# Causal attention in a fused four-layer kernel: rotary products in a buffer each, k's product at slot 3, and the output's statistics read from PSUM

**Profile.** How to read it: one execution, slowest core, us unless ns; L and a number is a source line. 1 busy time by engine, 2 the same in 40 slices (tenths; PEclk the granted TensorE clock), 3 DMA queues, 4 the chain that set the end, 5 groups by cost and what they waited for, 6 DMA issues and landing times.

```text
span 1346.1 us, 29476 instructions
## 1 busy us (share of the span) xinstructions
PE 1238.5 (92%) x10276; PEld 741.0 (55%) x10276; DVE 1063.5 (79%) x2973; ACT 849.7 (63%) x1588; POOL 666.3 (49%) x1002
## 2 busy tenths in 40 slices
PE   4999999877889899999999989998999999999996
PEld 2666666655634444444444444443676676676674
DVE  4788886777888899998999989977777777777753
ACT  4556565664468788878888878885544444444443
POOL 3555655666555566666666666554231232232221
PEclk9999999998879999998999999998999999999999
DMA  6100000012324555554555555511000000000000
GB/s 195 32 1 1 1 1 1 3 40 79 101 76 144 155 161 155 166 150 138 154 158 161 157 153 157 168 52 43 9 17 9 9 17 9 8 17 9 9 17 16
DMA packets 79735, 99.24 MB, mean 74 GB/s; under 512 B 11684, under 2 KB 56164, under 8 KB 79588
## 3 DMA queue, kind: packets, MB, share of 16 engines
q1 hardware_dynamic: 79588, 97.36, 24.3%
HBM read 41.69 MB, written 46.66 MB: 66 GB/s over the span
## 4 chain that ended last, share of the span: by engine, by line
PE 58%; DVE 14%; DMA 7%; issue 6%; POOL 6%; ACT 5%; SPq 2%; POOLq 0%; DVEq 0%; ACTq 0%
PE ps L1334 6%; PE ps L1280 5%; PE ps L1889 4%; PE ps L1933 4%; PE ps L1923 4%; PE ps L1913 4%; PE ps L1822 4%; DMA att_stacks<-att_laid_out 4%; PE ps L541 3%; PE ps L1835 3%; ACT att_e L1198 2%; PE ps L1294 2%; PE ps L1395 2%; PE ps L1815 2%; DMA att_prep<-att_prep 2%
## 5 line engine op out<-in xcount | busy, mean ns | idle before, releaser
L1198 ACT ACTIVATE att_e<-ps 128x512 f32<-128x512 f32 x640 | 349.5, 604 | 67.1 <-PE ps L1280 63.1
L1140 POOL TENSOR_SCALAR_AFFINE_SELECT att_e<-att_e 128x512 f32<-128x512 f32 (+1 forms) x320 | 174.3, 546 | 170.1 <-ACT att_e L1198 166.7
L1280 PE MATMUL ps<-att_stacks 50*128 50x384 bf16 (+3 forms) x1024 | 222.6, 310 | 35.9 <-ACT att_e L1198 20.9
L1294 PE MATMUL ps<-att_stacks 48*128 48x384 bf16 (+3 forms) x1024 | 217.5, 310 | 8.7 <-DVE att_top L1013 3.9
L1334 PE MATMUL ps<-att_e,att_v 128*32 128x256 f32 (+2 forms) x2560 | 211.3, 403 | 2.5 <-POOL att_e L1140 0.7
L1280 PEld LDWEIGHTS ps<-att_stacks 50*128 50x128 bf16 x1024 | 66.7, 95 | 217.2 <-issue 108.6
L1010 DVE TENSOR_REDUCE att_top<-ps 128x2 f32<-128x1024 f32 x128 | 155.5, 1217 | 34.5 <-PE ps L1314 32.0
L1012 DVE TENSOR_REDUCE att_top<-ps 128x2 f32<-128x768 f32 x128 | 121.4, 948 | 14.2 <-PE ps L1314 10.8
L1514 DVE TENSOR_REDUCE moe_top<-ps 128x1 f32<-128x512 f32 x128 | 84.3, 680 | 14.1 <-PE ps L1815 14.1
L1314 PEld LDWEIGHTS ps<-att_future_bf 64*128 64x128 bf16 x1280 | 75.5, 98 | 26.0 <-issue 3.2
L1314 PE MATMUL ps<-att_future_bf 64*128 64x128 bf16 (+1 forms) x1280 | 84.1, 208 | 0.0
(11 more groups left out here) (201 smaller groups left out, 2806.6 us busy)
## 6 DMA issues: line engine op xcount, KB each, us to landing
att_stacks<-att_laid_out SPq DMA_DIRECT2D x128, 192.0 KB
att_o_laid<-att_o_groupT SPq DMA_DIRECT2D x64, 256.0 KB, 3.3
att_laid_out<-att_prep SPq DMA_DIRECT2D x32, 384.0 KB, 3.0
att_prep<-att_prep SPq DMA_DIRECT2D x64, 128.0 KB, 2.4
att_laid_out<-att_prep SPq DMA_DIRECT2D x32, 256.0 KB, 3.1
x<-in_x SPq DMA_DIRECT2D x16, 256.0 KB, 3.0
att_laid_out<-att_prep SPq DMA_DIRECT2D x32, 128.0 KB, 2.9
att_o_heads<-att_o_laid SPq DMA_DIRECT2D x16, 256.0 KB, 3.4
```

Of the source, the lines that this page charges most:

```text
L1140: nc.gpsimd.affine_select(blocks, blocks, pattern, ALU.is_ge, 0.0, 0, -1).then_inc(causal_ok, 1)
L1198: nc.scalar.activation(e[:, j, i * N:i * N + N], ps[:, BK_SCORE + i, :], ACT.Exp, scale=DH ** -0.5).then_inc(exp_ok, 1)
L1280: last = nc.tensor.matmul(ps[:, BK_SCORE + i, c:c + N - tile * P], k_stack[rows, u, pair, tile * P:tile * P + P], q_stack[rows, u, pair, t ...
L1294: nc.tensor.matmul(top_bank(n, i)[:, c:c + (qt + 1) * P], q_stack[rows, u, head // 2, qt * P:qt * P + P], k_stack[rows, u, head // 2, 0:(q ...
```

**Starting point.**

- time, median of 3 runs: 1344.54 us (1339.79 to 1345.84)
- the profiled execution: 1347.78 us, span 1346.1 us
- TensorE matmul busy: 1238.5 us (92%)
- VectorE busy: 1063.5 us (79%)
- ScalarE busy: 849.7 us (63%)
- GpSimd busy: 666.3 us (49%)
- mean granted TensorE clock: 0.971

**Task.**

```python
def _forward(x, Wq, Wk, Wv, Wo):
    q = split_heads(x @ Wq.T)
    k = split_heads(x @ Wk.T)
    v = split_heads(x @ Wv.T)
    q = _apply_rope(q)          # t * cos + rot(t) * sin
    k = _apply_rope(k)
    scores = jnp.einsum('bhtd,bhsd->bhts', q, k) * scale
    causal = jnp.triu(jnp.ones((T, T), dtype=bool), k=1)
    scores = jnp.where(causal[None, None], -jnp.inf, scores)
    attn = jax.nn.softmax(scores, axis=-1)
    out = jnp.einsum('bhts,bhsd->bhtd', attn, v)
    out = out.transpose(0, 2, 1, 3).reshape(B, T, N_HEADS * HEAD_DIM)
    return out @ Wo.T

x = x + _layernorm(_L1_attn_ref(_layernorm(x, axis=-1), Wq, Wk, Wv, Wo), axis=-1)
```

**Modification.** Both rotary products and the turned one get a buffer for q and one for k, so k's no longer wait for q's addition. The product with Wk moves from slot 6 to 3, the turning of the late row of maxima from 4 to 6, that of the early row from 14 to 15. The output product's copy to y is gone: VectorE takes statistics from the PSUM bank at slot 10 and normalizes from it at slot 13 in one piece, and the bank is free after that. Several tasks of VectorE, GpSimd, ScalarE and the transfer queue move to other slots.

```diff
-SHARED = ((0, "aT", 2), (1, "q", 2), (4, "top_late", 0), (6, "k", 2), (9, "out", -2), (14, "top_early", 1),
+SHARED = ((0, "aT", 2), (1, "q", 2), (3, "k", 2), (6, "top_late", 0), (9, "out", -2), (15, "top_early", 1),
           (16, "v", 1))
...
-        by_cos, by_sin = space.take([N]), space.take([N])
-        by_sin_turned = space.take([N])
+        by_cos, by_sin = space.take([2, N]), space.take([2, N])
+        by_sin_turned = space.take([2, N])
...
 # outputs_free(pe, s), and use_shared after "out"
-            pe.wait_ge(y_ok, B - 1 + s)
+            pe.wait_ge(z_ok, B - 1 + s)
...
 # transfer queue, step
-                    if live(s):
-                        load_top_row(s, 1, u)
-                    if live(p):
                         load_heads(p)
                     if live(g):
                         turn(g, 1)
                         lay_out(g, 0, 0, u)
                     if live(s):
+                        load_top_row(s, 1, u)
                         store_group(s, 0)
                     if live(g):
-                        for part in range(1, PARTS):
-                            lay_out(g, 0, part, u)
+                        lay_out(g, 0, 1, u)
+                        lay_out(g, 0, 2, u)
                         lay_out(g, 1, 0, u)
...
+                        lay_out(g, 1, 1, u)
                         load_stacks(g, 0, 0, u)
                     if live(s):
                         store_group(s, 1)
                     if live(g):
-                        lay_out(g, 1, 1, u)
                         lay_out(g, 1, 2, u)
...
 # VectorE
-                    upto(dve, full_ok, k)
-                    nc.vector.tensor_tensor(by_cos[:, :], shared, cos[:, :], ALU.mult).then_inc(rope_ok, 1)
+                    upto(dve, full_ok, k - 1)
+                    nc.vector.tensor_tensor(by_cos[:, w, :], shared, cos[:, :], ALU.mult).then_inc(rope_ok, 1)
...
-                    upto(dve, turned_in, TURNED_IN * k)
-                    nc.vector.tensor_tensor(by_sin[:, :], shared, sin[:, :], ALU.mult).then_inc(rope_ok, 1)
+                    upto(dve, turned_in[w], TURNED_IN * g)
+                    nc.vector.tensor_tensor(by_sin[:, w, :], shared, sin[:, :], ALU.mult).then_inc(rope_ok, 1)
...
-                        for w, slot in enumerate((1, 6)):
+                        for w, slot in enumerate((1, 4)):
...
-                        if live(p) and n == 13:
+                        if live(p) and n == 14:
                             invert_sums(p)
-                        if live(m) and n == 10:
+                        if live(m) and n == 12:
                             split_top(m, 0)
+                        if live(done) and n == 10:
+                            dve.wait_ge(out_mm, done + 1)
+                            take_stats(core, ln_y, lambda t: shared_td[:, t, :])
                         if live(done) and n == 11:
-                            dve.wait_ge(y_ok, done + 1)
-                            take_stats(core, ln_y, lambda t: y[:, t, :])
-                        if live(done) and n == 12:
                             aggregate(core, dve, ln_y, done)
-                        if live(done) and n in (16, 17):
+                        if live(done) and n == 13:
                             dve.wait_ge(ln_y.rstd_done, done + 1)
-                            if n == 16:
-                                upto(dve, x_ok, done)
-                            half = normalize(nc, ln_y, lambda t: z[:, t, :], lambda t: y[:, t, :],
-                                             range(2 * (n - 16), 2 * (n - 15)))
-                            half.then_inc(z_ok, 1)
-                        if live(l) and n in (4, 5):
+                            upto(dve, x_ok, done)
+                            normalize(nc, ln_y, lambda t: z[:, t, :], lambda t: shared_td[:, t, :]).then_inc(z_ok, 1)
+                        if live(l) and n in (6, 7):
...
 # GpSimd
+                        if live(done) and n == 12:
+                            take_rstd(core, pool, ln_y, done)
                         if live(g):
-                            for w, slots_of in enumerate(((4, 6, 8), (9, 10, 13))):
+                            for w, slots_of in enumerate(((5, 6, 9), (8, 10, 12))):
...
-                        if live(done) and n == 14:
-                            take_rstd(core, pool, ln_y, done)
...
 # ScalarE
-                        for w, part_slots in enumerate(((6, 8), (10, 13))):
+                        for w, part_slots in enumerate(((6, 8), (9, 11))):
...
-                        if live(s) and n == 4:
+                        if live(s) and n == 6:
                             take_top_rows(s, 1)
...
-                        if live(done) and n == 10:
-                            act.wait_ge(out_mm, done + 1)
-                            upto(act, z_ok, 2 * done)
-                            nc.scalar.copy(y[:, :, :], shared_td).then_inc(y_ok, 1)
-                        if live(m) and n == 14:
+                        if live(m) and n == 15:
                             take_top_rows(m, 0)
...
-                        for t, slot in enumerate((15, 15, 18, 19)):
+                        for t, slot in enumerate((13, 14, 18, 19)):
```

More of the change, by code:

```diff
@@ L784, in causal_attention @@
         future_keys = future_bf[:, 2 * P:4 * P].rearrange("p (k i c) -> p k i c", k=2, i=2)
-        prep, stacks = L.sb("prep", [P, 12 * N]), L.sb("stacks", [P, 2 * NH * N])
+        prep, stacks = L.sb("prep", [P, 15 * N]), L.sb("stacks", [P, 2 * NH * N])
         space = Space(prep)
         a, aT = space.take([T, D]), space.take([2, N])
-        by_cos, by_sin = space.take([N]), space.take([N])
-        by_sin_turned = space.take([N])
+        by_cos, by_sin = space.take([2, N]), space.take([2, N])
+        by_sin_turned = space.take([2, N])
         full, rest = space.take([N]), space.take([N])
@@ L806, in causal_attention @@
         rsums_laid = nc.dram_tensor("att_rsums_laid", [NH, N], F32).ap()
-        y, z = L.sb("y", [P, T, D]), L.sb("z", [P, T, D])
+        z = L.sb("z", [P, T, D])
         ln_x, ln_y = Stats(L, "ln_x", with_shift=True), Stats(L, "ln_y")
@@ L811, in causal_attention @@
                           o_T[:, :].rearrange("p (t d) -> p t d", t=T), gau_x_ok)
-        made, ones_in = L.sem("made"), L.sem("ones_in")
-        v_made = L.sem("v_made")
+        made, filled = L.sem("made"), L.sem("filled")
         a_ok, aT_mm, aT_ok = L.sem("a_ok"), L.sem("aT_mm"), L.sem("aT_ok")
-        qk_mm, turned_in = L.sem("qk_mm"), L.sem("turned_in")
+        qk_mm, turned_in = L.sem("qk_mm"), [L.sem("q_turned_in"), L.sem("k_turned_in")]
         rope_ok, full_ok, rest_ok, part_ok = L.sem("rope_ok"), L.sem("full_ok"), L.sem("rest_ok"), L.sem("part_ok")
@@ L827, in causal_attention @@
         rsums_ok, rsums_out = L.sem("rsums_ok"), L.sem("rsums_out")
-        o_T_ok, out_mm, y_ok, z_ok, x_ok = (L.sem("o_T_ok"), L.sem("out_mm"), L.sem("y_ok"), L.sem("z_ok"),
-                                            L.sem("x_ok"))
+        o_T_ok, out_mm, z_ok, x_ok = L.sem("o_T_ok"), L.sem("out_mm"), L.sem("z_ok"), L.sem("x_ok")
         BK_SCORE, BK_TOP, BK_ATTN, BK_SHARED = 0, 2, 6, 7
@@ L890, in turn @@
                     for to, start in ((0, P // 2), (P // 2, 0)):
-                        sp.dma_start(by_sin_turned[to:to + P // 2, :],
-                                     by_sin[start:start + P // 2, :]).then_inc(turned_in, 16)
+                        sp.dma_start(by_sin_turned[to:to + P // 2, w, :],
+                                     by_sin[start:start + P // 2, w, :]).then_inc(turned_in[w], 16)
                 def lay_out(g, w, part, u):
@@ L997, in _ @@
                     sp.dma_start(k_stack[stack_rows(side, KS, KM), :, :, :].rearrange("r u h n -> r (u h) n"),
-                                 ones[:, :].unsqueeze(1).broadcast_to([2, NH, N])).then_inc(ones_in, 16)
+                                 ones[:, :].unsqueeze(1).broadcast_to([2, NH, N])).then_inc(filled, 16)
                 run_steps(sp, step, FIRST_STEP, 3, 13, B + 1)
@@ L1060, in step @@
                                 rotate_sin(g, w)
-                        if live(p) and n == 13:
+                        if live(p) and n == 14:
                             invert_sums(p)
-                        if live(m) and n == 10:
+                        if live(m) and n == 12:
                             split_top(m, 0)
+                        if live(done) and n == 10:
+                            dve.wait_ge(out_mm, done + 1)
+                            take_stats(core, ln_y, lambda t: shared_td[:, t, :])
                         if live(done) and n == 11:
-                            dve.wait_ge(y_ok, done + 1)
-                            take_stats(core, ln_y, lambda t: y[:, t, :])
-                        if live(done) and n == 12:
                             aggregate(core, dve, ln_y, done)
-                        if live(done) and n in (16, 17):
```

(31 more changed lines are left out.)

**Estimate beforehand.** TensorE and VectorE in lockstep (293 and 288 us busy in 315 us) bound the attention, with 28 us as ceiling. 1.3 us a step, 18 us, less 1 to 2 us at the end gave 1328 us, range 1313 to 1342 us.

**Effect.** Run time went up by 2.5%.

The changed kernel took 1376.99 us in the median of 4 runs (1373.9 to 1381.29), the kernel before 1342.7 us beside it: a ratio of 1.025, 95% interval 1.0219 to 1.0281. It is slower by 34 us, where 1328 us, some 16 us less than before, was forecast.

The account below looks back on a forecast made before the run.

Parts of the forecast that it names:

- the product with Wk, made earlier, would end TensorE's wait of up to 2.9 us a step for late exponentials: Attention steps: k's product three slots earlier gives about 1.7 us more, covering most of ScalarE's 1.97 us wait before the exponentials.
- The step that the prediction read, with 1.97 us: Attention step in the timeline: ScalarE stood 1.97 us for GpSimd's addition of k; TensorE awaited exponentials for 2.85 us.
- 1.3 us of it would reach the step: Attention: 1.3 us gained a step, 18 us over fourteen steps, of a ceiling of 2.0 us a step, 28 us.
- the wait for the stacks (the copies of q and k that the scores read) would shrink: TensorE at the scores: k's last part ends a slot sooner, against a wait of 4.3 us over 9.1 steps.
- the end would lose 1 to 2 us: End of the attention: VectorE waits for GpSimd's rstd inside one piece, costing 1 to 2 us.
- The way to slower that was named: Attention steps: late row's landing and crowded GpSimd add 1.9 us a step, 27 us, ending near 1353 us; slower 0.10.
- A late row of maxima that lands too late for slot 10: Attention: late row turned two slots later; copy, two issues and landing just fit before slot 10; shares the 1.9 us.
- GpSimd crowded in slots 8 to 12: Attention slots 8 to 12: GpSimd crowded, sharing with the late row the 1.9 us of new waits a step.

**Why the prediction was wrong.**

The main cause of the slowdown is the output path that reads PSUM. With that path alone put back (ScalarE's copy to y, statistics and normalization from the copy, GpSimd's rstd at slot 14) the ratio to the kernel before fell from 1.025 to 1.0086: 22 of the 34 us. Some 15 of them lay at the end, where the last two outputs held a bank that the next layer's first matmuls need; in the attention's steps, of 20 slots each, GpSimd's rstd at slot 12 had come ahead of its masks, and with the path back slots 9 to 15 took 11.75 us a step instead of 12.61. With the early row of maxima, its split and the sums' reciprocal put back too, it fell to 1.0019 (1.0005 to 1.0034): another 9 us. What is left of the change then gains nothing: about 2.5 us are lost. That is k's product at slot 3 with buffers of its own, the late row at 6, and several smaller moves (the statistics of x, the parts of q and k, the order of the transfer queue), which were not tested one by one.

**That the product with Wk, made earlier, would end TensorE's wait of up to 2.9 us a step for late exponentials: right for the long wait, wrong in its size and its reason.** The longest such wait fell to 0.7 us, and slot 10 from 2.4 us or more to 1.2 to 1.4. But shorter waits came in other slots: together they fell only from 13.7 to 8.7 us in 315 us, and to 10.9 us with the output path and the early row put back. Nor did ScalarE wait less for GpSimd's addition of k. The step that the prediction read, with 1.97 us, was the longest of ten; their mean was 0.68 us, and 0.89 after the change. What ended the long wait was not tested by itself. It stayed away with the copy of y back at slot 10, so that copy's leaving was not needed; that k's cast now comes a slot earlier, ahead of that copy, may be what did it.

**That 1.3 us of it would reach the step: wrong, and the step of the sum that failed in the attention.** The gain was counted where a wait ends, and the cost where the work goes to was left out. In the one PSUM bank the late row at slot 6 now stands behind VectorE's sine product of k, and TensorE waited 0.58 us a step for it. Slots 3 to 6 grew from 6.48 to 7.5 us in every kernel with k at slot 3 and the late row at 6, 1.04 us a step; the part of it that is not this wait was not traced to one task. Slots 9 to 15 gave 1.16 us with the output path and the early row put back (13.01 to 11.85), but the forecast had no term for most of that: against the steps of the kernel before with the clock at 1.00 (12.15 us in the mean) the gain is 0.3 us, and the other 0.86 us is that the clock no longer fell to 0.50 there, as it had in five of eleven steps. Moving work inside slots 3 to 8 didn't help. With VectorE's sine product ahead of the slot's reduction, TensorE waited for the reduction, and slots 3 to 6 took 7.52 us; with the late row at slot 7, slots 3 to 8 kept their sum of 10.4 us. TensorE and VectorE had 2.4 and 2.9 us a step to spare, and a wait that is taken away at one of them came back under another name.

**That the wait for the stacks (the copies of q and k that the scores read) would shrink since k's last part ends sooner: wrong.** It doubled, from 4.3 to 8.7 us in 315 us, though k's last part did end sooner: 9.6 us before the next step instead of 8.7, in the mean of eleven steps. k's stacks stand behind the early row in a transfer queue that issues in order, and the row had moved a slot later; the stacks were issued 3.6 us before the step's end instead of 4.3. With the row, its split and the reciprocal in their old slots it was 4.8 us, and the wait fell to 1.8 us.

**That the end would lose 1 to 2 us: the term most mis-sized, 14.8 us.** What was counted, VectorE's wait for GpSimd's rstd, is about right: with the bank of the last two outputs released by a copy again, the stretch took 55.8 us instead of 68.6, 2.0 us over the kernel before. What was missed is another waiter: the next layer's first two steps write the same bank, and it came free after the normalization instead of after a 0.58 us copy. TensorE stood 5.0 and 6.3 us, its granted clock fell from 1.00 to 0.50 while it did nothing, and sixteen matmuls behind each wait took 3.78 us instead of 2.05. The Trainium skill, in "TensorE: Matmul & The Clock Gate", section "What's actually happening", says the half clock is the default state and activity lifts it; this trace agrees with its 0.50 after the idle stretch.

**The way to slower that was named** had two parts. A late row of maxima that lands too late for slot 10 hardly came about: TensorE waited 0.27 us for it in one of the sixteen steps, and with the row a slot later still in none. GpSimd crowded in slots 8 to 12 did: its masks held TensorE 0.73 us a step. But one wait moved away doesn't shorten the step: with k's last part a slot later the masks were in time, TensorE waited 5.6 us in 315 for a reduction instead, and the ratio was 1.0289.

What stays open is which of the early row, its split and the reciprocal holds the stacks back most, and whether another placement of k between slots 3 and 6 would keep what slots 9 to 15 gave without the loss in slots 3 to 6.

**What to carry to other kernels.**

A buffer's release is a promise to everyone who waits for it, in the next stage too: before a copy out of PSUM is saved, list all who write that bank afterwards, and put the new chain (here statistics, rstd, normalization) in front of each of them. Where two engines run in lockstep with little to spare, price a move by what both ends of it do to the sum of the slots, not by the wait that it removes, and take that wait from all steps and not from the one with the longest. Compare steps at the same granted clock. In a queue that issues in order, an item that is ready sooner starts no sooner than the one ahead of it.

**What the runs showed of the hardware that was not expected.**

Reading the bank did not make VectorE's normalization slower in the steps, but only since GpSimd held up the other form. The group of lines, before (from the copy in SBUF) and after (from PSUM), 500 to 815 us (busy us, mean ns):

```profile
L266 DVE TENSOR_SCALAR att_z<-att_y,att_ln_y_moments,att_ln_y_rstd 128x128 f32<-128x128 f32 x36 | 14.8, 451 | 0.0
```

```profile
L266 DVE TENSOR_SCALAR att_z<-ps,att_ln_y_moments,att_ln_y_rstd 128x128 f32<-128x128 f32 x36 | 12.3, 404 | 2.9 <-POOL att_ln_y_rstd L240 2.3
```

The mean of 451 ns is one of two kinds. From the copy, 18 instructions took 334 to 336 ns, with GpSimd's mask beside them for 2 ns at most; the other 18 took 546 to 584 ns, with the mask beside them for 406 to 506 ns. From PSUM all 36 took 398 to 412 ns, though GpSimd worked beside every one. The Trainium skill, in "VectorE: DVE Perf Modes", section "Why PSUM operands drop a tier", has float32 from PSUM in the slowest mode. The trace agrees where no mask ran: 334 to 336 ns against 398 to 412. The Trainium skill, in "SBUF — State Buffer", section "Who interferes with whom", says such an instruction between SBUF buffers can block on GpSimd. The traces agree for the mask: with the output path and the early row put back only 9 of the 36 ran beside it and took 582 to 585 ns, and the other 27 took 333 to 342.

The second surprise is that a wait of TensorE of 5.0 us cost 6.7 us, since the sixteen matmuls behind it ran at the lower clock for 3.78 us.

The third is that the clock fell in the steady steps too, with TensorE busy for 93% of the stretch. In the kernel before it fell to 0.50 within slots 10 to 14 in five of eleven steps, beside or behind the long wait for exponentials, and slots 9 to 15 took 13.3 to 15.8 us there instead of 12.1 to 12.3. The kernels without the long wait showed no such fall in these slots. That the wait is the cause is argued from this, not tested.
